# Masks in one pass, diagonals on ScalarE, and another order of x products, x1 tiles, sigmoids and weight sums, in the adjacency stage of an attention and expert kernel

## The chip, the cores and the metric

The kernel runs on one core of a Trainium2 chip. The core has five engines that run side by side and wait for each other by semaphores: TensorE (PE, matrix products), VectorE (DVE), ScalarE (ACT), GpSimd (POOL) and SyncE (SP, here only a queue that issues DMAs). The metric is the device time of one execution in microseconds (us). Before the change it is 526.06 us in the median of three runs (521.16 to 527.73).

## What is computed

Four batches of 512 tokens, 512 features (x) and 128 context features. First an adjacency is learnt from the context and added to x with a layer norm of x itself; then a mixture of eight experts with ternary weights is added.

```python
def _L0_xattn_ref(h, adj_raw, Wq, Wk, gamma_raw):
    ...
    sim = jnp.einsum('bhnd,bhmd->bnm', Q, K) / (jnp.sqrt(jnp.float32(d)) * H)
    k = max(1, int(n * TOP_K_RATIO))
    topk_vals = jax.lax.top_k(sim, k)[0]
    threshold = topk_vals[:, :, -1:]
    sparse_mask = (sim >= threshold).astype(sim.dtype)
    A_learned = jax.nn.sigmoid(sim) * sparse_mask
    A_learned = (A_learned + jnp.swapaxes(A_learned, -1, -2)) * 0.5
    gamma = jax.nn.sigmoid(gamma_raw)
    return (1.0 - gamma) * adj_raw + gamma * A_learned
...
x = x + _L0_xattn_ref(ctx_512, _layernorm(x, axis=-1), ...)
x = x + _L0_ffn_ref(_layernorm(x, axis=-1), ...)
```

The expert part takes the two best of eight experts per token; each expert's gate, up and down weights (1024 x 512 each, 24 matrices in all) are scaled by their mean magnitude and rounded to -1, 0 or 1.

## The kernel before

Tokens lie in 16 tiles of 128 rows, four to a batch. The program is written out by hand for each engine, and each engine works its list in order; only semaphores bind the lists together.

**Opening.** TensorE projects the context to Q and K and makes the similarities `sim` (16 tiles of 128x512); ScalarE scales them by SIM_SCALE as it copies them (L745). VectorE takes statistics and searches for each row's threshold by four rounds of counts (L1018), with the rounding of weights in between.

**Weights beside it.** The 24 weight matrices come in one by one on SP's queue into four stages. ScalarE's `magnitude(n)` (L731) sums a matrix's magnitudes, TensorE's `weight_sums(g)` (L532) adds the sums of a group of matrices over the partitions, VectorE's `weight_scales(g)` (L937, L939) makes the scales from them, and then ScalarE (L738) or VectorE (L945) rounds each matrix and VectorE clips it (L951). A kept matrix is written to DRAM from POOL's queue. In the adjacency stage the groups are (13, 14), (15, 16), (17, 18), (19, 20), named by their first member; batch b has group 13 + 2b, of which VectorE rounds the first member and ScalarE the second.

**Adjacency, batch by batch (the stage that the change is about).**
- VectorE, `thresholds(b)`: for each of four tiles a mask of what lies above the searched value (L1096, the value LOWEST where it does), an addition of the similarities (L1101), the eight largest of the rest (L1105), and from them the exact threshold `thr`. It works in two halves of two tiles. Then `weight_scales`, then `adjacency(b)` (L1115), which multiplies the sigmoids in `sig` by the mask of the threshold, then `rounded`, statistics of the batch before (L1066, L1074, L1075), clips, and `row_scales(b + 1)` (L1082): four 128x128 diagonals of the scales a1, by which TensorE multiplies x.
- ScalarE: `sigmoids(b)` (L765), then `x1_rows(b - 1)`: x1 tiles out of PSUM (L770, `x1_out`), copies of transposed x1 (L778, `copy_x1T`), the DMA that stores the batch's x1 (L789); then a rounding and two magnitudes for the next group. A first x1 tile needs nothing but TensorE's adjacency products; the sigmoids wait for those too, since `sig` is read by them.
- TensorE: `weight_sums`, then per tile `x_term` (L565, diagonal times x), `transposes` of the batch before (L588) and `logits` (L596), then `adjacency_term(b)` (L575, L577). `x_term(b, t)` needs the x1 tile t of the batch before to be out of its bank; `transposes(i)` needs x1 tile i; `logits(i)` needs ScalarE's copy of it.

**After it** come the second layer norm, the router, the placing of the tokens, and the experts' loop over 39 tiles of 128 token rows, which the change does not touch.

Of the kernel before, what the change touches and what calls it, by code (L numbers as in the profile page):

```python
# [19 lines left out]
P = 128  # L20
# [33 lines left out]
def build(nc, x, ctxT, wqT, wkT, gamma, routerT, gateT, upT, downT, out):  # L54
# [32 lines left out]
    ARENA = 13392  # L87
    SIM_SCALE = 1.0 / (float((D // 4) ** 0.5) * 4)

# [9 lines left out]
    with ctx:  # L99
# [3 lines left out]
        def sem(name):  # L103
            return ctx.enter_context(nc.semaphore(name))
# [161 lines left out]
        s_sig = sem("sigmoids_ready")  # L266
        s_adj = sem("adjacency_ready")
        s_diag = sem("row_scales_ready")
        s_diag_used = sem("row_scales_used")
# [247 lines left out]
        def _(pe):  # L517
# [86 lines left out]
            for b in range(1, B):  # L604
                weight_sums(group(13 + 2 * b))
                for t in range(RT):
                    x_term(b, t)
                    transposes(RT * (b - 1) + t)
                    if t:
                        logits(RT * (b - 1) + t - 1)  # L610
                logits(RT * b - 1)
                adjacency_term(b)
            for t in range(RT):
# [104 lines left out]
        def _(act):  # L718
# [43 lines left out]
            def sigmoids(b):  # L762

                for t in range(RT):
                    nc.scalar.activation(sig[:, t, :], sim[:, RT * b + t, :], ACT.Sigmoid).then_inc(s_sig, 1)  # L765

# [14 lines left out]
            def x1_rows(b):  # L781

                first = RT * b
                x1_out(first)
                for t in range(1, RT):
                    x1_out(first + t)
                    copy_x1T(first + t - 1)
                act.wait_ge(s_x1, first + RT)
                act.dma_start(sums[b * N:(b + 1) * N, :].rearrange("(t p) h -> p t h", p=P),  # L789
                              x_all[:, first:first + RT, :]).then_inc(s_x1_stored[b], 16)  # L790
                copy_x1T(first + RT - 1)

            rounded(12)
            magnitude(14)
            act.wait_ge(s_searched, 2)
            sigmoids(0)
            rounded(14)
            magnitude(15)
            magnitude(16)
            for b in range(1, B):  # L800
                act.wait_ge(s_x1p, RT * b)
                sigmoids(b)
                x1_rows(b - 1)
                rounded(14 + 2 * b)
                if b < B - 1:
                    magnitude(15 + 2 * b)
                    magnitude(16 + 2 * b)
            nc.scalar.activation(g_rest_exp[:, :], g_sig[:, :], ACT.Exp)
            x1_rows(B - 1)
            magnitude(21)  # L810
# [62 lines left out]
        def _(dve):  # L873
# [108 lines left out]
            chain(V.tensor_tensor(nw[:, 0, 0, :], mean[:, 0, :], rstd[:, 0, :], ALU.mult))  # L982
            chain.note(V.tensor_scalar(b1[:, :], nw[:, 0, 0, :], g_rest[:, :], -1.0, ALU.mult, ALU.mult))
            sim_stats(3)
# [91 lines left out]

            def row_scales(b):

                if b >= 2:
                    dve.wait_ge(s_diag_used, b - 1)  # L1080
                for t in range(RT):
                    chain.note(V.tensor_scalar(diag[b % 2][:, t, :], ident_f[:, :], a1[:, RT * b + t:RT * b + t + 1],  # L1082
                                               None, ALU.mult))
                chain.settle()
                V.engine_nop().then_inc(s_diag, 1)

            def thresholds(b):
# [4 lines left out]
                for half in range(2):  # L1092
                    marks = []
                    for t in (2 * half, 2 * half + 1):
                        i = RT * b + t
                        chain.note(V.tensor_scalar(below[t % 2], sim[:, i, :], now[:, 0, i:i + 1], LOWEST,  # L1096
                                                   ALU.is_gt, ALU.mult))
                        marks.append(chain.n)
                    for t in (2 * half, 2 * half + 1):
                        chain.after(marks[t % 2])  # L1100
                        chain.note(V.tensor_tensor(below[t % 2], below[t % 2], sim[:, RT * b + t, :], ALU.add))  # L1101
                        marks[t % 2] = chain.n
                    for t in (2 * half, 2 * half + 1):
                        chain.after(marks[t % 2])
                        chain.note(V.max(m8[:, t, :], below[t % 2]))  # L1105
                    chain.settle()
# [10 lines left out]

            row_scales(0)
            thresholds(0)
# [4 lines left out]
            clip(13)  # L1124
            row_scales(1)
            clip(14)
            for b in range(1, B):
                chain.restart()
                thresholds(b)
                weight_scales(group(13 + 2 * b))  # L1130
                adjacency(b)
                rounded(13 + 2 * b)
                x1_stats(b - 1)
                x1_ends(b - 1)
                clip(13 + 2 * b)
                if b < B - 1:
                    row_scales(b + 1)
                clip(14 + 2 * b)
# [255 lines left out]
```

## Time and profile before

| | us |
|---|---|
| median of three runs | 526.06 (521.16 to 527.73) |
| the profiled execution's own time | 524.02 |
| its span, first to last instruction | 522.3 |
| busy: PE / DVE / ACT / POOL | 346.1 / 441.4 / 355.1 / 133.9 |
| mean granted TensorE clock | 0.826 of 2.4 GHz |
| chain that ended last | PE 35%, DVE 23%, issue 14%, DMA 13%, ACT 8% |

Times of rows are microseconds from the start of the span unless marked ns. A line number is that of the kernel before. The tensor named `arena` holds several tiles: in this stage the sigmoids, the diagonals, x and the masked similarities; `arena_w` holds the similarities and weights; `bank` is PSUM. The adjacency stage lies between about 136 and 230 us; the experts' loop begins at about 268 us. A float32 matmul of the program shows as two matmuls in the trace, so four x products read x8.

### The profile page before, as it was taken

Reading aid. Unit: us, or ns where it says so; the run is one execution under the profiler, and the core shown is the slowest. Engines: PE = TensorE matmul, PEld = TensorE weight load, DVE = VectorE, ACT = ScalarE, POOL = GpSimd, SP = SyncE. Lnnn points to the kernel's source line nnn. Section 1 sums busy time; section 2 is a strip of 40 time slices with the busy share of each in tenths; the row PEclk is TensorE's granted clock in tenths of the full one; section 3 lists DMA queues with packets and bytes.
Section 4 is the critical chain, followed back from the end, with each engine's and each line's share of the span. In section 5 each row is a group of like instructions: output and inputs, shape, how many; then the busy total and the mean of one; then the engine's idle time right before and its main releaser. Section 6 shows DMA issues by size and latency. Waiting matters only on the chain.

```text
span 522.3 us, 7802 instructions
## 1 busy us (share of the span) xinstructions
PE 346.1 (66%) x1940; PEld 193.5 (37%) x1940; DVE 441.4 (85%) x1045; ACT 355.1 (68%) x424; POOL 133.9 (26%) x118
## 2 busy tenths in 40 slices
PE   5920000000288696961358999999999999999970
PEld 2410000000155464751324555444544555555430
DVE  5889997989799999988898888888878888888850
ACT  3689295655785958758646777767767777777740
POOL 6000100000010000000061434445444554554231
PEclk9975555555598888985559999999999999999995
DMA  6999999999949978350419966757765545444323
GB/s 188 379 429 345 380 376 402 408 408 407 398 168 424 418 285 334 105 219 1 164 45 387 337 151 175 163 116 205 212 169 121 85 69 83 70 65 76 44 41 40
DMA packets 24661, 116.10 MB, mean 222 GB/s; under 512 B 2929, under 2 KB 5233, under 8 KB 17713
## 3 DMA queue, kind: packets, MB, share of 16 engines
q1 hardware_dynamic: 12288, 76.74, 38.9%
q0 software_dynamic: 10224, 34.71, 26.9%
q10 hardware_dynamic: 2112, 4.19, 2.2%
q8 instruction: 20, 0.33, 0.3%
q14 instruction: 17, 0.13, 0.1%
HBM read 79.81 MB, written 35.83 MB: 221 GB/s over the span
## 4 chain that ended last, share of the span: by engine, by line
PE 35%; DVE 23%; issue 14%; DMA 13%; ACT 8%; POOL 4%; DVEq 0%; POOLq 0%; SPq 0%; ACTq 0%
PE bank L667 16%; PE bank L687 8%; DMA rounded_weights<-w_out 6%; DVE arena L1018 5%; ACT w_junk L731 3%; DMA arena<-x_in 3%; PE bank L565 3%; DVE w_out L945 3%; POOL arena L493 3%; DVE w_out L951 2%; DMA out<-arena,tile_tokens 2%; PE bank L677 2%; POOL out L501 1%; PE bank L588 1%; PE bank L596 1%
## 5 line engine op out<-in xcount | busy, mean ns | idle before, releaser
L667 PE MATMUL bank<-arena_w,arena 128*128 x624 | 142.9, 383 | 1.5 <-issue 1.3
L501 POOL DMA_INDIRECT out<-arena,tile_tokens x39 | 69.2, 1774 | 119.2 <-DMA out<-arena,tile_tokens 105.9
L731 ACT ACTIVATE w_junk<-arena_w 128x4096 int8<-128x4096 f32 x24 | 86.7, 3612 | 6.5 <-DMA arena_w<-upT_in 5.8
L667 PEld LDWEIGHTS bank<-arena_w,arena 128*128 128x128 bf16 x624 | 60.1, 99 | 68.2 <-issue 5.4
L532 PE MATMUL bank<-abs_part,ones_f 128*128 128x1 f32 (+2 forms) x36 | 9.4, 330 | 102.5 <-DVE wscale L939 58.0
L687 PE MATMUL bank<-arena_w,arena 128*128 x312 | 73.7, 379 | 1.4 <-ACT arena L836 1.3
L826 ACT ACTIVATE arena<-bank 128x512 f32<-128x512 f32 x78 | 46.7, 598 | 39.2 <-PE bank L667 39.2
L1286 DVE TENSOR_TENSOR arena<-bank,arena 128x512 f32<-128x512 f32 x78 | 53.6, 688 | 23.1 <-ACT arena L830 22.9
L493 POOL DMA_INDIRECT arena<-token_rows,tile_tokens x39 | 45.3, 1161 | 83.2 <-DMA token_rows<-arena 63.6
L484 POOL DMA_DIRECT2D rounded_weights<-w_out x18 | 10.3, 576 | 177.6 <-DVE w_out L951 177.4
L1293 DVE TENSOR_REDUCE arena<-arena 128x1 f32<-128x1024 f32 x39 | 47.6, 1220 | 4.0
L830 ACT ACTIVATE arena<-arena 128x512 f32<-128x512 f32 x78 | 49.2, 631 | 2.5
L738 ACT ACTIVATE w_out<-arena_w,wscale 128x4096 int16<-128x4096 f32 x7 | 26.0, 3709 | 34.2 <-DVE wscale L939 34.2
L532 PEld LDWEIGHTS bank<-abs_part,ones_f 128*128 128x128 f32 x36 | 8.2, 284 | 104.8 <-issue 64.9
L1018 DVE TENSOR_SCALAR_CACHE_REDUCE arena<-arena_w,now 128x512 f32<-128x512 f32 x64 | 44.2, 743 | 0.1
L844 ACT ACTIVATE arena<-bank,arena 128x512 f32<-128x512 f32 x39 | 26.8, 687 | 22.7 <-DMA out<-arena,tile_tokens 17.6
L836 ACT COPY arena<-bank 128x1024 bf16<-128x1024 bf16 x39 | 38.8, 995 | 2.1 <-PE bank L677 2.1
L687 PEld LDWEIGHTS bank<-arena_w,arena 128*128 128x128 bf16 x312 | 29.1, 98 | 29.5 <-issue 2.2
L1297 DVE TENSOR_SCALAR arena<-arena 128x1024 f32<-128x1024 f32 x39 | 30.5, 781 | 1.4
L945 DVE TENSOR_SCALAR w_out<-arena_w,wscale 128x4096 int16<-128x4096 f32 x11 | 25.9, 2352 | 5.2 <-DMA rounded_weights<-w_out 4.7
L1300 DVE TENSOR_SCALAR arena<-arena 128x1024 bf16<-128x1024 f32 x39 | 27.1, 696 | 2.2
L565 PE MATMUL bank<-arena 128*128 128x512 f32 x32 | 24.1, 864 | 7.1 <-ACT arena L770 7.1
(218 smaller groups left out, 584.7 us busy)
## 6 DMA issues: line engine op xcount, KB each, us to landing
rounded_weights<-w_out POOLq DMA_DIRECT2D x18, 1024.0 KB, 10.5
arena_w<-gateT_in SPq DMA_DIRECT2D x8, 2048.0 KB, 12.0
arena_w<-upT_in SPq DMA_DIRECT2D x8, 2048.0 KB, 9.9
arena_w<-downT_in SPq DMA_DIRECT2D x8, 2048.0 KB, 12.3
arena_w<-rounded_weights SPq DMA_DIRECT2D x12, 1024.0 KB, 7.5
arena_w<-rounded_weights SPq DMA_DIRECT2D x12, 512.0 KB
arena<-x_in SPq DMA_DIRECT2D x4, 1024.0 KB, 7.4
out<-arena ACTq DMA_DIRECT2D x4, 1024.0 KB, 8.5
```

The source lines that it names most:

```text
L493: pool.indirect_dma_start(xr_f[i % ROWS_AHEAD], None, rows_dram[:, :], bass.IndirectOffsetOnAxis(ap=tile_tokens[:, i:i + 1], axis=0)).then ...
L501: pool.indirect_dma_start(sums[:, :], bass.IndirectOffsetOnAxis(ap=tile_tokens[:, i:i + 1], axis=0), y_sb[i % 2], None, compute_op=ALU.add ...
L565: last = nc.tensor.matmul(bank[2 + t][:, :], diag[b % 2][:, t, :], x_all[:, b * RT + t, :], start=True, stop=False)
L667: last = nc.tensor.matmul(bank[2 * hf + m][:, :], xT[par][:, k, :], slot_w[:, bass.ds(at + (m * WLEN + k * I + hf * 512), 512)], start=(k ...
L687: last = nc.tensor.matmul(bank[6 + par][:, :], aT[par][:, k, :], slot_w[:, bass.ds(at + (2 * WLEN + k * H), H)], start=(k == 0), stop=(k = ...
L731: nc.scalar.activation(w_junk[:, :], stage[stage_of[n]], ACT.Abs, accum_out=abs_part[:, n:n + 1]).then_inc(s_abs, 1)
L826: nc.scalar.activation(relu_sb[hf], bank[2 * hf][:, :], ACT.Relu).then_inc(s_act_order, 1)
L830: nc.scalar.activation(sq_sb[hf], relu_sb[hf], ACT.Square).then_inc(s_sq, 1)
L945: V.tensor_scalar(rounded_int(n), stage[stage_of[n]], wscale[:, n:n + 1], 1.0, ALU.mult, ALU.min).then_inc(s_w8[stage_of[n]], 1)
L1018: chain.note(V.tensor_scalar(junk[i % RT], sim[:, i, :], now[:, 0, i:i + 1], None, ALU.is_gt, ALU.add, accum_out=now[:, 1, i:i + 1]))
L1286: V.tensor_tensor(act_sb[:, hf * 512:(hf + 1) * 512], bank[2 * hf + 1][:, :], sq_sb[hf], ALU.mult).then_inc(s_act, 1)
L1293: chain(V.tensor_reduce(top, act_sb, AX.X, ALU.max, apply_absolute_value=True))
```

## The change

The similarities are scaled by a further 2^-40, which ScalarE's sigmoid undoes by its own scale. So a mask of ones that is subtracted from the similarities pushes what lies above the searched value below all others, and one VectorE instruction takes the place of mask and addition. The diagonals go from VectorE to ScalarE, where they stand before the sigmoids of batch 0, behind them, and behind the copies of batches 1 and 2, with a new semaphore for the scales a1 and b1. ScalarE makes the four x1 tiles of a batch, then stores them, and only then the next sigmoids and the four copies. TensorE makes its four x products in a row, then transposes and logits, and `weight_sums` comes behind these. On VectorE `weight_scales` comes behind `adjacency(b)` in batches 1 to 3.

```diff
-    SIM_SCALE = 1.0 / (float((D // 4) ** 0.5) * 4)
+    SHRUNK = 2.0 ** -40
+    SIM_SCALE = SHRUNK / (float((D // 4) ** 0.5) * 4)
...
             for b in range(1, B):
-                weight_sums(group(13 + 2 * b))
                 for t in range(RT):
                     x_term(b, t)
+                for t in range(RT):
                     transposes(RT * (b - 1) + t)
                     if t:
                         logits(RT * (b - 1) + t - 1)
                 logits(RT * b - 1)
+                weight_sums(group(13 + 2 * b))
                 adjacency_term(b)
...
-                    nc.scalar.activation(sig[:, t, :], sim[:, RT * b + t, :], ACT.Sigmoid).then_inc(s_sig, 1)
+                    nc.scalar.activation(sig[:, t, :], sim[:, RT * b + t, :], ACT.Sigmoid,
+                                         scale=1.0 / SHRUNK).then_inc(s_sig, 1)
...
                 first = RT * b
-                x1_out(first)
-                for t in range(1, RT):
+                for t in range(RT):
                     x1_out(first + t)
-                    copy_x1T(first + t - 1)
                 act.wait_ge(s_x1, first + RT)
                 act.dma_start(sums[b * N:(b + 1) * N, :].rearrange("(t p) h -> p t h", p=P),
                               x_all[:, first:first + RT, :]).then_inc(s_x1_stored[b], 16)
-                copy_x1T(first + RT - 1)
+
+            def copies(b):
+
+                for t in range(RT):
+                    copy_x1T(RT * b + t)
+
+            def row_scales(b):
+
+                act.wait_ge(s_coefs, 1)
+                if b >= 2:
+                    act.wait_ge(s_diag_used, b - 1)
+                for t in range(RT):
+                    diagonal = nc.scalar.mul(diag[b % 2][:, t, :], ident_f[:, :], a1[:, RT * b + t:RT * b + t + 1])
+                diagonal.then_inc(s_diag, 1)
 
             rounded(12)
             magnitude(14)
+            row_scales(0)
             act.wait_ge(s_searched, 2)
             sigmoids(0)
+            row_scales(1)
             rounded(14)
             magnitude(15)
             magnitude(16)
             for b in range(1, B):
-                act.wait_ge(s_x1p, RT * b)
+                x1_rows(b - 1)
                 sigmoids(b)
-                x1_rows(b - 1)
+                copies(b - 1)
+                if b < B - 1:
+                    row_scales(b + 1)
                 rounded(14 + 2 * b)
                 if b < B - 1:
                     magnitude(15 + 2 * b)
                     magnitude(16 + 2 * b)
...
-            chain.note(V.tensor_scalar(b1[:, :], nw[:, 0, 0, :], g_rest[:, :], -1.0, ALU.mult, ALU.mult))
+            V.tensor_scalar(b1[:, :], nw[:, 0, 0, :], g_rest[:, :], -1.0, ALU.mult, ALU.mult).then_inc(s_coefs, 1)
...
-                        chain.note(V.tensor_scalar(below[t % 2], sim[:, i, :], now[:, 0, i:i + 1], LOWEST,
-                                                   ALU.is_gt, ALU.mult))
+                        chain.note(V.scalar_tensor_tensor(below[t % 2], sim[:, i, :], now[:, 0, i:i + 1], sim[:, i, :],
+                                                          ALU.is_gt, ALU.subtract, reverse1=True))
                         marks.append(chain.n)
-                    for t in (2 * half, 2 * half + 1):
-                        chain.after(marks[t % 2])
-                        chain.note(V.tensor_tensor(below[t % 2], below[t % 2], sim[:, RT * b + t, :], ALU.add))
-                        marks[t % 2] = chain.n
...
-            row_scales(0)
             thresholds(0)
             weight_scales(group(13))
             adjacency(0)
             rounded(13)
             clip(12)
             clip(13)
-            row_scales(1)
             clip(14)
             for b in range(1, B):
                 chain.restart()
                 thresholds(b)
+                adjacency(b)
                 weight_scales(group(13 + 2 * b))
-                adjacency(b)
                 rounded(13 + 2 * b)
                 x1_stats(b - 1)
                 x1_ends(b - 1)
                 clip(13 + 2 * b)
-                if b < B - 1:
-                    row_scales(b + 1)
                 clip(14 + 2 * b)
```

For the last batch ScalarE keeps the old turns of x1 tile and copy.

TensorE's list at the start of batch 1, behind batch 0's adjacency products, before (L532 is the weight sum, L565 an x product, L588 a tile's transposes, L596 a tile's logits, L575 and L577 adjacency products):

```order
L532 MATMUL bank<-abs_part,ones_f 128x2
L565 MATMUL bank<-arena 128x512
L588 MATMUL bank<-ident_f,arena 128x128 x4
L565 MATMUL bank<-arena 128x512
L588 MATMUL bank<-ident_f,arena 128x128 x4
L596 MATMUL bank<-router_c,arena 128x8 x4
L565 MATMUL bank<-arena 128x512
L588 MATMUL bank<-ident_f,arena 128x128 x4
L596 MATMUL bank<-router_c,arena 128x8 x4
```

(The fourth tile's product, transposes and logits, the logits of the last tile and the adjacency products follow.)

The same place after the change (line numbers are those of the changed kernel: L567 an x product, L590 transposes, L598 logits, L534 the weight sum, L577 the first adjacency product):

```order
L567 MATMUL bank<-arena 128x512 x4
L590 MATMUL bank<-ident_f,arena 128x128 x8
L598 MATMUL bank<-router_c,arena 128x8 x4
L590 MATMUL bank<-ident_f,arena 128x128 x4
L598 MATMUL bank<-router_c,arena 128x8 x4
L590 MATMUL bank<-ident_f,arena 128x128 x4
L598 MATMUL bank<-router_c,arena 128x8 x8
L534 MATMUL bank<-abs_part,ones_f 128x2
L577 MATMUL bank<-arena,g_ident 128x512
```

The x products stand together, and the weight sum has moved from the front of the batch to behind the last logits.

VectorE's list for batch 1 after the change (L1112 the fused mask, L1117 the eight largest, L1127 the adjacency, L963 and L965 the weight scales, L971 the rounding, L1092 to L1101 statistics of the batch before):

```order
L1112 SCALAR_TENSOR_TENSOR arena<-arena_w,now 128x512 x2
L1117 MAX m<-arena 128x8 x2
L1119 TENSOR_TENSOR pick<-pick,m 128x32
L1120 TENSOR_REDUCE thr<-pick 128x4
L1127 SCALAR_TENSOR_TENSOR arena<-arena_w,thr,arena 128x512 x4
L963 TENSOR_SCALAR wmean<-bank 128x2
L965 RECIPROCAL wscale<-wmean 128x2
L971 TENSOR_SCALAR w_out<-arena_w,wscale 128x4096
L1092 BN_STATS st<-arena 128x6 x4
```

Before, the weight scales stood ahead of the adjacency; the rounding and all behind it stand after the weight scales in both.

## Rows read from the trace of the kernel before

**Rows 1.** Chain that ended last, in order of time: start us, us, what.

```profile
156.20 2.08 ACT arena L765 x4
...
164.31 0.96 PE bank L565 x2
...
168.42 3.71 ACT w_out L738
...
185.22 1.67 PE bank L565 x2
...
192.23 3.71 ACT arena_w L738
...
203.34 2.08 ACT arena L765 x4
...
206.14 2.05 PE bank L565 x2
```

**Rows 2.** Busy time by stretch: length, PE, PEld, DVE, ACT, POOL, PEclk, DMA share, GB/s.

```profile
137.00:221.00 84.00, 65.79 (x325) 44.82 (x326) 82.67 (x130) 63.15 (x59) 3.98 (x6) 0.85 0.77 299
...
159.00:160.00 1.00, 1.00 (x2) 0.50 (x3) 1.00 (x3) 0.43 (x1) 0.00 (x0) 0.71 1.15 492
...
210.00:211.00 1.00, 1.00 (x5) 0.46 (x4) 1.00 (x1) 0.25 (x1) 0.00 (x0) 0.69 0.00 0
```

**Rows 3.** Waits, 135 to 232 us: who waited for whom, us, times, longest.

```profile
DVE st L1066 <- ACT arena L770: 1.4, 2, 0.9
...
DVE arena_w L951 <- ACT arena_w L738: 0.3, 1, 0.3
```

**Rows 4.** Timeline of ScalarE: start, us, engine, line, operation, out<-in.

```profile
140.08 2.17 ACT L765 ACTIVATE arena<-arena_w 128x512 f32<-128x512 f32 x4
145.09 3.71 ACT L738 ACTIVATE w_out<-arena_w,wscale 128x4096 int16<-128x4096 f32 x1 [2.84 <-DVE wscale L939]
...
158.19 1.24 ACT L770 ACTIVATE arena<-bank,b 128x512 f32<-128x512 f32 x2
...
165.75 0.42 ACTq L789 DMA_DIRECT2D out<-arena  x1
...
216.09 3.71 ACT L738 ACTIVATE arena_w<-arena_w,wscale 128x4096 int16<-128x4096 f32 x1
```

**Rows 5.** Timeline of VectorE, the same columns.

```profile
136.54 0.87 DVE L1082 TENSOR_SCALAR arena<-ident_f,a 128x128 f32<-128x128 f32 x4 [2.20 <-issue]
...
137.56 0.88 DVE L1096 TENSOR_SCALAR arena<-arena_w,now 128x512 f32<-128x512 f32 x2
138.36 1.28 DVE L1101 TENSOR_TENSOR arena<-arena,arena_w 128x512 f32<-128x512 f32 x2
139.56 1.28 DVE L1105 MAX8 m<-arena 128x8 f32<-128x512 f32 x2
...
144.64 0.16 DVE L937 TENSOR_SCALAR wmean<-bank 128x2 f32<-128x2 f32 x1
...
144.91 2.72 DVE L1115 SCALAR_TENSOR_TENSOR arena<-arena_w,thr,arena 128x512 f32<-128x512 f32 x4
...
209.25 2.35 DVE L945 TENSOR_SCALAR arena_w<-arena_w,wscale 128x4096 int16<-128x4096 f32 x1
...
229.88 0.19 DVE L912 TENSOR_TENSOR nw<-st 128x16 f32<-128x16 f32 x1
```

**Rows 6.** Timeline of TensorE, the same columns.

```profile
140.85 6.12 PE L565 MATMUL bank<-arena 128*128 128x512 f32 x8
147.69 1.12 PE L575 MATMUL bank<-arena,g_ident 128*128 128x512 f32 x2 [0.72 <-DVE arena L1115]
...
156.25 0.38 PE L532 MATMUL bank<-abs_part,ones_f 128*128 128x2 f32 x2 [1.30 <-ACT w_junk L731]
...
224.24 1.04 PE L588 MATMUL bank<-ident_f,arena 128*128 128x128 f32 x8
...
228.19 1.90 PE L596 MATMUL bank<-router_c,arena 128*128 128x8 f32 x16
```

More of the change, by code:

```diff
@@ L267, in build @@
         s_adj = sem("adjacency_ready")
+        s_coefs = sem("x_coefs_ready")
         s_diag = sem("row_scales_ready")
@@ L808, in _ @@
             nc.scalar.activation(g_rest_exp[:, :], g_sig[:, :], ACT.Exp)
-            x1_rows(B - 1)
+            for t in range(RT):
+                x1_out(RT * (B - 1) + t)
+                if t:
+                    copy_x1T(RT * (B - 1) + t - 1)
+            act.wait_ge(s_x1, TT)
+            act.dma_start(sums[(B - 1) * N:T, :].rearrange("(t p) h -> p t h", p=P),
+                          x_all[:, TT - RT:TT, :]).then_inc(s_x1_stored[B - 1], 16)
+            copy_x1T(TT - 1)
             magnitude(21)
@@ L1075, in x1_ends @@
                 chain.note(V.tensor_reduce(x1_min[:, tiles], x_all[:, tiles, :], AX.X, ALU.min))
[L1077 to L1085, printed above, removed]
             def thresholds(b):
```

## The prediction

> **What bounds the kernel now.** I read the chain of waits in order of time first, to see which engines the time of this stage runs through. From batch to batch the chain is ScalarE's and TensorE's: four sigmoid tiles (L765), an x1 tile, then TensorE's ping-pong of x products (L565), transposes (L588) and logits with ScalarE's copies, then ScalarE's rounding (L738) and two magnitudes (L731). The rounding starts at 168.42, 192.23 and 216.09, 23.8 us a turn; from its start to the next sigmoids it is 203.34 - 192.23 = 11.11 us [rows 1, 4]. Second, the engines' busy time over the stage: VectorE works 82.67 of 84 us, TensorE 65.79 and ScalarE 63.15 [rows 2]. So there are two near bounds: VectorE has hardly a gap, and ScalarE with TensorE forms a loop that is no shorter. Third, the waits: VectorE waits 1.4 us (twice) for x1 tiles and 0.3 us for ScalarE's rounding, all at the stage's end [rows 3]. That end is what counts: VectorE's last statistics give way to the second layer norm at 229.88 [rows 5], and what follows (router, ranks, gather, then experts in which TensorE is back to back) is a serial chain that the diff leaves alone. I take it that each microsecond by which 229.88 moves moves the kernel's end.
>
> **VectorE's work.** Per half batch a pair of masks starts at 137.56, its additions at 138.36, the maxima at 139.56: 0.80 and 1.20 us, so 4.0 per batch for both halves. The fused instruction is not in the trace with a subtraction, but L1115 is the same form on the same shape, four in 2.72 us. Saved: 4.0 - 2.7 = 1.3 per batch. The four diagonals took 0.87, say 0.9 [rows 5]. Together 2.2 per batch, 8.8 us of VectorE's time in four batches. Bounds for the fused one: 0.60 each like the addition (1.6 saved), and 1.0 each, the mask and the addition it replaces, with nothing saved; as the walk below leaves VectorE idle, neither end moves the sum. The factor of 2^-40 is a power of two: the search, its flags and its durations stay as they are.
>
> **Diagonals on ScalarE.** No 128x128 scaling of ScalarE with a column of scales is in this stage. Four in a row cost at least the 0.87 that VectorE took [rows 5] and at most the 2.17 of four activations of 512 columns [rows 4]; a quarter of the columns puts it near the low end, I take 1.2. The Trainium skill ("ScalarE: Activation LUTs", What ACT_TABLE_LOAD costs) prices an activation at 186 ns + 0.833 ns a column + 93 ns for a pointer operand, with 93 ns overlapped; as an estimate from that page four of them take 1.27 us and the sum would be 0.1 us higher. The similarities (L745) are scaled by the same call without a table load of their own. The added wait for s_coefs is over before the search begins.
>
> **The walk, batch 0.** VectorE reaches adjacency(0) at 144.91 - 0.9 - 1.3 = 142.7 and ends it at 145.4 [rows 5]. ScalarE has its magnitude done at 140.08, adds 1.2 (141.3), so TensorE starts x products at about 141.4 in place of 140.85, and after the same 6.12 us is free at 147.5. Before, it began the adjacency products at 147.69, after waiting 0.72 us for VectorE [rows 4, 6]. So of VectorE's 2.2 us only 0.2 arrive. Those products took until 156.25 - 1.30 = 154.95, 7.26 us [rows 6]; now until 154.75. ScalarE: sigmoids 141.3 to 143.4, second diagonals to 144.6, rounding from there in place of 145.09 [rows 4], the x1 stage of batch 0 at 156.20 - 0.5 = 155.7.
>
> **The walk, batches 1 to 3.** From ScalarE's free time to TensorE's first x product pass 206.14 - 205.42 = 0.72 us, the sigmoids (203.34 + 2.08) no longer ahead of it [rows 1]. Then come four x products in a row. At full clock a pair of matmuls is 0.96 [rows 1]. What comes behind them now stands in the trace as the last batch's tail: transposes from 224.24, last logits from 228.19 for 1.90, hence 5.8 us [rows 6]. And here is the new wait: weight_sums stands behind the logits, VectorE's weight_scales waits for it, and ScalarE's rounding and all of VectorE's later work for that. The sum takes 0.38 [rows 6], weight_scales 144.91 - 144.64 = 0.3 [rows 5]: 6.5 us from the first transpose to the rounding. Beside TensorE's part ScalarE makes four x1 tiles (two take 1.24), issues the store (0.42 on its queue) and makes four sigmoids (2.1): about 5.0 us, ready as the first transpose ends [rows 4]. The next diagonals follow the copies, while the sum is not there yet. All this costs nothing; if the diagonals took 2.17 they would stick out by some 0.5 us a batch. Moved too: the x1 store is issued about 7 us earlier than 165.75 [rows 4], in a stretch with time to spare before anyone reads its semaphore; SP's weight loads hang on the roundings, VectorE's now late by 3 to 6 us, while the magnitudes that read them stand most of a batch later in ScalarE's list.
>
> Batch 1: x products from 156.4, TensorE idle only since 154.75; before, the clock fell in the slice 159 to 160 (mean 0.71) after a pause from 154.95 [rows 2, 6], so I take the high level: 156.4 + 3.84 = 160.25, rounding at 166.75 (was 168.42), next x1 stage at 177.85. VectorE, through with adjacency(1) at about 161.5, idles until 166.4.
> Batch 2: x products from 178.6, after a pause of 4.9 us (166.4 + 7.26 = 173.7). Before, with a like pause, products began at 206.14 at 1.2 GHz and the clock rose in the slice 210 to 211 (mean 0.69, so near 210.6): 4.4 us slow; a first pair took 2.05, a second 1.67 [rows 1, 2]. In 4.4 us fit 2.4 pairs, 1.6 more at 0.96: 5.9 us. Rounding at 178.6 + 5.9 + 6.5 = 191.0 (was 192.23), x1 stage at 202.15.
> Batch 3 likewise: 202.9 + 12.4 = 215.3 (was 216.1).
> So ScalarE's loop is 23.5 to 24.3 us a turn, as before (2.1 of sigmoids taken off its path, two more logits, the sum and weight_scales put on), and 0.8 ahead at the end. VectorE though starts its rounding(19) at 215.3, where it was 209.25 [rows 5]: 6.0 later. From there to 229.88 were 20.6 us, less the 1.7 of waits that vanish [rows 3], as ScalarE's x1 tiles are done by 225: 18.9. The stage ends at 234.2.
>
> **Sum.** 234.2 - 229.9 = 4.3 us later. Against the profiled execution's 524.02 that is 528.3; that execution stands 2 us under the median of 526.06, from which it would be 530.4. I forecast 529, 0.6% slower.
>
> **Rivals.**
> *Clock stays high* (chance 0.17). If batches 2 and 3 found TensorE at 2.4 GHz, their x products took 3.84 in place of 5.9, 4.2 us off: no change, about 525. Against it: the pause of 4.9 us, longer than the one before batch 1 (154.95 to 159, with a short sum within it), after which the clock fell [rows 2, 6].
> *VectorE is the bound and gives its 8.8 us* (0.12): 82.67 of 84 busy speaks for it [rows 2], time 517 from the median. It needs weight_sums at TensorE before VectorE is through with adjacency(b), about 5 us earlier than the walk has it; the program order forbids that unless the x stage shrinks to nothing.
> *The slow side* (0.08): TensorE at 1.2 GHz through each x stage to its last logits, since x products now start a stage alone after a pause. Then x products are 2.05 + 3 x 1.67 = 7.1 [rows 1], and the 5.8 behind them about 9, stretched as a product is (1.67 against 0.96): 4.3 us in each of batches 2 and 3 and 6.4 in batch 1, 15 on top of 4.3, so about 545. It passes 2% if the rise comes more than some 8 us after the first x product, where it came after 4.4. The Trainium skill ("TensorE: Matmul & The Clock Gate", What's actually happening) says "the default state is throttled, and activity releases the throttle"; by it a denser stage is released no later than before, which speaks against this rival.
> *The fused mask does not pay, or costs more* (0.08, with the diagonals at their upper bound): VectorE has 3 to 5 idle us a batch in the walk, so up to there nothing; diagonals at 2.17 add 1 + 0.5 + 0.5 = 2 us, 531.
> The forecast itself: 0.55.
>
> **Numbers.** Within the likeliest case batch 1 at the low clock adds 2.1, the diagonals 2, and the runs of before spread from 521.16 to 527.73. The range 521 to 534 takes in the high clock and leaves out VectorE as the bound and the slow side. A change of 2% is 10.5 us, about what a measurement of this kernel can tell from none; even the full 8.8 of VectorE is less. Faster by over 2%: 0.03; slower by over 2%: 0.07; within: 0.90.
>
> **What would show it.** Fused masks at 0.66 to 0.7 each and VectorE's busy time down by 8 to 9 us, yet new idle time ahead of weight_scales of 3 to 5 us a batch, put down to TensorE's sum; ScalarE's roundings near 166.8, 191 and 215; four x products in a row taking 3.8 us in batch 1 and about 6 in 2 and 3; layer norm 2 near 234. If weight_scales waits for nobody, or VectorE's last statistics end before 229, the forecast is wrong at its core; if they end at 234 and the kernel is no slower, the fixed tail was not fixed.

## The result, and the profile after

| | before | after |
|---|---|---|
| median of 17 runs each, us | 526.10 | 531.27 |
| the profiled execution: own time, span | 524.02, 522.3 | 534.85, 533.1 |
| adjacency stage in the profiled execution | 95.8 | 100.1 |
| from there to the span's end | 292.4 | 296.7 |
| busy DVE / ACT / PE | 441.4 / 355.1 / 346.1 | 432.2 / 359.8 / 349.5 |

After over before is 1.0109, 95% interval 1.0075 to 1.0143, so about 5.7 us slower (4 to 7.5). The chip has a slower state, whose executions the ratios leave out and the medians hold; of the profiled executions only that of e4 below was in it. Forecast were 529 and a stage 4.3 us longer. The stage is measured here and below from VectorE's conversion of the search's last flags (134.09 before, 136.31 after) to the first operation of layer norm 2 (229.88 and 236.42).

VectorE does 9.2 us less and the kernel is slower. The page's busy times and its chain by engine, of after:

```profile
PE 349.5 (66%) x1914; PEld 196.8 (37%) x1940; DVE 432.2 (81%) x1013; ACT 359.8 (67%) x440; POOL 133.4 (25%) x118
...
PE 37%; DVE 21%; DMA 16%; issue 12%; ACT 8%; POOL 3%; SPq 0%; POOLq 0%; ACTq 0%; DVEq 0%
```

The stretch of [rows 2] after the change (length, PE, PEld, DVE, ACT, POOL, PEclk, DMA share, GB/s):

```profile
137.00:221.00 84.00, 66.21 (x317) 45.49 (x318) 66.79 (x94) 69.53 (x75) 5.59 (x6) 0.83 0.77 306
```

VectorE fell from 82.67 to 66.79 of 84 us. That is 15.9 us, more than the 8.8 which its list lost; the rest is work that it had not reached by 221. The waits of after, 137 to 238 us (who waited for whom, us, times, longest), say where it stood:

```profile
DVE wmean L963 <- PE bank L534: 11.2, 3, 4.4
...
ACT arena_w L741 <- DVE wscale L965: 3.1, 2, 2.1
```

The first did not exist before: the weight scales (L963) wait for the weight sum (L534) in each of batches 1 to 3. The chain that ended last, in order of time, batches 2 and 3:

```profile
190.88 1.84 PE bank L598 x16
192.72 0.43 PE bank L534 x2
193.37 0.18 DVE wscale L965
193.67 3.57 issue
...
214.76 1.84 PE bank L598 x16
216.60 0.43 PE bank L534 x2
217.26 0.18 DVE wscale L965
217.53 2.35 DVE arena_w L971
```

Where [rows 1] went from ScalarE's copies straight into ScalarE's rounding, the chain now goes last logits, weight sum (L534), weight scales, rounding. In the last batch it turns into VectorE's list at 217.53 and stays there to the end. (The "issue" of 3.57 us is ScalarE's rounding, which the chain passes over.)

VectorE's timeline after, the answer to [rows 5] (start, us, engine, line, operation, out<-in, count, idle time before and its releaser):

```profile
136.31 0.17 DVE L1065 CAST flags_i<-bank 128x16 int32<-128x16 f32 x1 [0.62 <-PE bank L558]
...
138.85 1.41 DVE L1112 SCALAR_TENSOR_TENSOR arena<-arena_w,now 128x512 f32<-128x512 f32 x2
140.18 1.28 DVE L1117 MAX8 m<-arena 128x8 f32<-128x512 f32 x2
...
162.18 2.74 DVE L1127 SCALAR_TENSOR_TENSOR arena<-arena_w,thr,arena 128x512 f32<-128x512 f32 x4 [3.12 <-ACT arena L768]
169.28 0.16 DVE L963 TENSOR_SCALAR wmean<-bank 128x2 f32<-128x2 f32 x1 [4.36 <-PE bank L534]
...
193.17 0.16 DVE L963 TENSOR_SCALAR wmean<-bank 128x2 f32<-128x2 f32 x1 [3.55 <-PE bank L534]
...
217.06 0.16 DVE L963 TENSOR_SCALAR wmean<-bank 128x2 f32<-128x2 f32 x1 [3.32 <-PE bank L534]
...
217.53 2.35 DVE L971 TENSOR_SCALAR arena_w<-arena_w,wscale 128x4096 int16<-128x4096 f32 x1
...
236.42 0.19 DVE L938 TENSOR_TENSOR nw<-st 128x16 f32<-128x16 f32 x1
```

A pair of fused masks takes 140.18 - 138.85 = 1.33 us from start to start. The rounding of the last batch starts at 217.53; it was 209.25. From it to layer norm 2 are 18.9 us.

ScalarE's timeline after, the answer to [rows 4]:

```profile
143.12 1.26 ACT L805 ACTIVATE arena<-ident_f,a 128x128 f32<-128x128 f32 x4
...
161.44 2.19 ACT L768 ACTIVATE arena<-arena_w 128x512 f32<-128x512 f32 x4 [0.50 <-ACT arena L774]
...
169.74 3.71 ACT L741 ACTIVATE w_out<-arena_w,wscale 128x4096 int16<-128x4096 f32 x1 [0.95 <-DVE wscale L965]
...
193.63 3.71 ACT L741 ACTIVATE arena_w<-arena_w,wscale 128x4096 int16<-128x4096 f32 x1 [0.95 <-DVE wscale L965]
...
217.52 3.71 ACT L741 ACTIVATE arena_w<-arena_w,wscale 128x4096 int16<-128x4096 f32 x1 [2.13 <-DVE wscale L965]
```

A diagonal set costs 1.26 us. In batches 1 and 2 it stands ahead of a wait that would be there anyway: in batch 3, which makes none, the wait for the scales is 2.13 in place of 0.95.

TensorE's timeline after, the answer to [rows 6]:

```profile
159.35 3.67 PE L567 MATMUL bank<-arena 128*128 128x512 f32 x8 [2.47 <-ACT arena L774]
162.86 1.04 PE L590 MATMUL bank<-ident_f,arena 128*128 128x128 f32 x8
...
168.68 0.57 PE L534 MATMUL bank<-abs_part,ones_f 128*128 128x2 f32 x2
...
169.10 2.05 PE L577 MATMUL bank<-arena,g_ident 128*128 128x512 f32 x2
...
181.56 5.37 PE L567 MATMUL bank<-arena 128*128 128x512 f32 x8 [3.86 <-ACT arena L774]
...
205.46 5.37 PE L567 MATMUL bank<-arena 128*128 128x512 f32 x8 [3.85 <-ACT arena L774]
```

### The profile page after: what moved, and what is told of

The parts are those of the page before. It is cut to its first block, busy times and chain, and to the rows that moved or that the text cites. A ratio compares the mean times of both kernels' runs of the same rounds, so it can differ in the third digit from the quotient of the medians.

```text
span 533.1 us, 7758 instructions
## 1 busy us (share of the span) xinstructions
PE 349.5 (66%) x1914; PEld 196.8 (37%) x1940; DVE 432.2 (81%) x1013; ACT 359.8 (67%) x440; POOL 133.4 (25%) x118
## 4 chain that ended last, share of the span: by engine, by line
PE 37%; DVE 21%; DMA 16%; issue 12%; ACT 8%; POOL 3%; SPq 0%; POOLq 0%; ACTq 0%; DVEq 0%
PE bank L670 18%; PE bank L690 9%; DMA rounded_weights<-w_out 8%; ACT w_junk L734 5%; DVE arena L1044 4%; DMA arena<-x_in 3%; DMA out<-arena,tile_tokens 3%; PE bank L680 2%; DVE w_out L971 2%; POOL arena L495 2%; PE bank L598 2%; PE bank L567 2%; DVE w_out L977 2%; PE bank L654 1%; POOL out L503 1%
## 5 line engine op out<-in xcount | busy, mean ns | idle before, releaser
L670 PE MATMUL bank<-arena_w,arena 128*128 x610 | 143.1, 385 | 4.3 <-DVE arena L1294 2.3
L503 POOL DMA_INDIRECT out<-arena,tile_tokens x39 | 67.5, 1730 | 126.6 <-DMA out<-arena,tile_tokens 109.3
L534 PE MATMUL bank<-abs_part,ones_f 128*128 128x1 f32 (+2 forms) x36 | 10.1, 350 | 97.3 <-DVE wscale L965 57.9
L690 PE MATMUL bank<-arena_w,arena 128*128 x300 | 71.1, 379 | 2.2 <-ACT arena L862 1.3
L486 POOL DMA_DIRECT2D rounded_weights<-w_out x18 | 11.9, 667 | 183.4 <-DVE w_out L977 183.2
L534 PEld LDWEIGHTS bank<-abs_part,ones_f 128*128 128x128 f32 x36 | 9.2, 315 | 99.0 <-issue 65.6
L971 DVE TENSOR_SCALAR w_out<-arena_w,wscale 128x4096 int16<-128x4096 f32 x11 | 25.9, 2353 | 6.5 <-DMA rounded_weights<-w_out 5.8
L567 PE MATMUL bank<-arena 128*128 128x512 f32 x32 | 19.9, 778 | 10.6 <-ACT arena L774 10.2
## 6 DMA issues: line engine op xcount, KB each, us to landing
rounded_weights<-w_out POOLq DMA_DIRECT2D x18, 1024.0 KB, 11.2
```

The costliest lines, as they stand in the source:

```text
L503: pool.indirect_dma_start(sums[:, :], bass.IndirectOffsetOnAxis(ap=tile_tokens[:, i:i + 1], axis=0), y_sb[i % 2], None, compute_op=ALU.add ...
L670: last = nc.tensor.matmul(bank[2 * hf + m][:, :], xT[par][:, k, :], slot_w[:, bass.ds(at + (m * WLEN + k * I + hf * 512), 512)], start=(k ...
L690: last = nc.tensor.matmul(bank[6 + par][:, :], aT[par][:, k, :], slot_w[:, bass.ds(at + (2 * WLEN + k * H), H)], start=(k == 0), stop=(k = ...
L971: V.tensor_scalar(rounded_int(n), stage[stage_of[n]], wscale[:, n:n + 1], 1.0, ALU.mult, ALU.min).then_inc(s_w8[stage_of[n]], 1)
```

## The experiments

Theory: the late weight sum costs the time, because VectorE's and ScalarE's lists queue up behind weight_scales. Rivals: the diagonals on ScalarE cost it; the masks do not pay; or the clock of TensorE decides, through the pause ahead of the x products. Times are medians of 12 executions (6 for e2 and e4; 17 for after) against runs of before on the same chip; "stage" is the stage of the one profiled execution less the 95.8 of before. No run but e6 does work that neither before nor after has.

| kernel | edit | time, us | ratio to before, 95% | stage |
|---|---|---|---|---|
| after | the change | 531.27 | 1.0109 [1.0075, 1.0143] | +4.3 |
| e1 | after, sum in front | 522.64 | 0.9935 [0.9894, 0.9976] | -4.0 |
| e7 | after, sum behind x products | 522.64 | 0.9944 [0.9907, 0.9981] | -3.0 |
| e2 | before, sum and scales late | 539.45 | 1.0201 [1.0102, 1.0300] | +10.7 |
| e5 | before, diagonals on ScalarE | 530.40 | 1.0074 [1.0033, 1.0114] | +3.9 |
| e3 | before, masks | 526.17 | 0.9985 [0.9945, 1.0025] | -3.2 |
| e10 | e3 again | 526.64 | 0.9958 [0.9916, 1.0001] | -0.7 |
| e8 | e1, TensorE in old turns | 528.04 | 1.0028 [0.9984, 1.0073] | +2.4 |
| e4 | e1, diagonals on VectorE | 521.29 | 0.9893 [0.9835, 0.9952] | -4.4 |
| e11 | e4 again | 524.37 | 0.9967 [0.9931, 1.0004] | -5.1 |
| e6 | e4 and idle products | 521.51 | 0.9893 [0.9849, 0.9937] | -5.1 |
| e9 | after, statistics ahead of the scales | 530.60 | 1.0078 [1.0033, 1.0124] | +1.4 |

**Undo the late sum alone (e1, then e7).**

```diff
             for b in range(1, B):
+                weight_sums(group(13 + 2 * b))
                 for t in range(RT):
                     x_term(b, t)
...
                 logits(RT * b - 1)
-                weight_sums(group(13 + 2 * b))
```

> The changed kernel with one edit undone: TensorE's weight_sums stands in front of a batch's x products again (VectorE's weight_scales stays behind adjacency(b)). Theory (the late sum is the cost): weight_scales waits for nobody; VectorE goes from adjacency(3) straight to its rounding, some 9 us earlier than in the changed kernel; ScalarE's roundings come 1 us earlier per batch (they then wait for its own diagonals only). From the end of magnitude(14) to the second layer norm 84 us, where before has 89.8 and the changed kernel 93.3. Time some 5 us under before, about 521. Rival (the four x products in a row, or the diagonals on ScalarE, are the cost): within 1 us of the changed kernel, about 531. Rival (the stage's gains never arrive): as before, 526.

522.64 us: the one matmul pair in front makes the kernel 1.7% faster than after (0.9935 over 1.0109; about 1.2 to 2.3% by the two intervals) and a little faster than before, near the 521 that were expected. ScalarE's roundings in e1, which come 21.1 and 20.0 us after one another where after has 23.9:

```profile
167.73 3.71 ACT L741 ACTIVATE w_out<-arena_w,wscale 128x4096 int16<-128x4096 f32 x1 [0.76 <-DMA rounded_weights<-w_out]
...
188.87 3.70 ACT L741 ACTIVATE arena_w<-arena_w,wscale 128x4096 int16<-128x4096 f32 x1
...
208.82 3.71 ACT L741 ACTIVATE arena_w<-arena_w,wscale 128x4096 int16<-128x4096 f32 x1
```

None of them waits for the scales. The clock gives a part of the gain: TensorE's x products took 3.67 us in all three batches of e1, and 5.37 in two of after. Over the batches that is 3.4 us, of the 8.3 by which e1's stage is shorter. In e7 the sum stands between the x products and the transposes.

```diff
                 for t in range(RT):
                     x_term(b, t)
+                weight_sums(group(13 + 2 * b))
                 for t in range(RT):
                     transposes(RT * (b - 1) + t)
...
-                weight_sums(group(13 + 2 * b))
```

> The changed kernel with weight_sums between the x products and the transposes. Theory (what costs is that transposes and logits stand ahead of the sum): nearly all of e1_sum_first is had, the scales are ready before VectorE is through with adjacency(b); 0.4 us a batch more than e1_sum_first on ScalarE's loop, time 3 us under before or better. Rival (any place behind the x products costs the same): as the changed kernel, 1.1% slower than before.

The same 522.64. So it is not the place at the very front that counts, but that the sum is there before VectorE is through with adjacency(b). In e7 one batch had its x products at 5.16 us after a pause of 4.68; the time did not suffer. Together e7's x products took 1.9 us less than those of after, and its stage 7.3 us less, so the rival of the clock explains a small part at most.

**Move the sum in the kernel before (e2).**

```diff
             for b in range(1, B):
-                weight_sums(group(13 + 2 * b))
                 (x terms, transposes, logits)
+                weight_sums(group(13 + 2 * b))
...
                 thresholds(b)
-                weight_scales(group(13 + 2 * b))
                 adjacency(b)
+                weight_scales(group(13 + 2 * b))
```

> The kernel before with the suspected cause alone: weight_sums behind the logits of the batch, and weight_scales behind adjacency(b); masks, diagonals, x products and x1 tiles as before. Theory: the rounding of ScalarE comes 1.8 us later per batch, VectorE's rounding of the last batch 10 to 12 us later, and the second layer norm follows: +10 us, about 536 (2% slower). Rival (the sum's place costs nothing, TensorE is ahead anyway): within 1 us of before.

2.0% slower (1.0 to 3.0), stage 10.7 us longer. Waits of VectorE in e2, 137 to 233 us:

```profile
DVE wmean L937 <- PE bank L532: 11.3, 3, 5.8
```

11.3 us of this one wait, a stage 10.7 us longer: VectorE was idle for only 1.3 of 84 us before [rows 2], so the wait arrives nearly whole. This is the theory shown without masks, diagonals or a new order of the x products.

**Diagonals alone (e5).**

```diff
             def row_scales(b):
-                    chain.note(V.tensor_scalar(diag[b % 2][:, t, :], ident_f[:, :], a1[...], None, ALU.mult))
+                    diagonal = nc.scalar.mul(diag[b % 2][:, t, :], ident_f[:, :], a1[...])
...
                 sigmoids(b)
                 x1_rows(b - 1)
+                if b < B - 1:
+                    row_scales(b + 1)
                 rounded(14 + 2 * b)
```

> The kernel before with the diagonals on ScalarE alone (two sets around the first sigmoids, then behind the copies of batches 1 and 2). Theory: ScalarE's chain with TensorE sets the roundings, and gets 2.4 us longer ahead of batch 1 and 1.2 in batches 1 and 2: the last x1 tiles come 4.8 us later, time +4 to +5, about 530.5. Rival (VectorE is the bound): 3.8 us off VectorE, time 522 to 526.

530.40, as expected. ScalarE's diagonals and last rounding in e5:

```profile
196.78 1.28 ACT L800 ACTIVATE arena<-ident_f,a 128x128 f32<-128x128 f32 x4
197.96 3.70 ACT L739 ACTIVATE arena_w<-arena_w,wscale 128x4096 int16<-128x4096 f32 x1
...
221.13 3.71 ACT L739 ACTIVATE arena_w<-arena_w,wscale 128x4096 int16<-128x4096 f32 x1
```

That rounding was at 216.09 [rows 4]: 5.0 us later, of which this execution was 1.1 late from the start of the stage. The 3.9 that are left are those of the stage. They are less than four sets at 1.26, and not the sets alone: counted from the flags, ScalarE also finished its last magnitude ahead of the stage 1.9 us later than in before (143.08 - 135.23 against 140.08 - 134.09). The price of the edit is that of the ratio, 0.3 to 1.1%. VectorE, relieved of 0.9 a set, waits for ScalarE's roundings, as in batch 2:

```profile
201.69 1.23 DVE L965 TENSOR_SCALAR arena_w<-arena_w 128x4096 bf16<-128x4096 int16 x1 [2.36 <-ACT arena_w L739]
```

So ScalarE with TensorE was the bound of before, with VectorE close behind, and sets that are hidden in batches 1 and 2 of after cost 0.7% where nothing hides them.

**Masks alone, twice (e3, e10).**

```diff
-  V.tensor_scalar(below[t % 2], sim[:, i, :], now[:, 0, i:i + 1], LOWEST, ALU.is_gt, ALU.mult)
-  V.tensor_tensor(below[t % 2], below[t % 2], sim[:, RT * b + t, :], ALU.add)
+  V.scalar_tensor_tensor(below[t % 2], sim[:, i, :], now[:, 0, i:i + 1], sim[:, i, :],
+                         ALU.is_gt, ALU.subtract, reverse1=True)
```

> The kernel before with the one-pass masks (and the similarities' scale with the sigmoid's) alone. Theory (ScalarE with TensorE sets the turn, VectorE only at its start and end): VectorE loses 1.3 us a batch, the scales of group 13 and so ScalarE's second rounding come 1.3 us earlier, the rest of VectorE's 5.3 us turns into waiting; time 1.3 to 2 us under before. Rival (VectorE is the bound): all 5.3 us arrive, 1% faster.

> The kernel of e3_masks_only again, for a second trace: there the stage was 3.2 us shorter than in before, and the time only 0.15% with an interval that holds nothing as well as 0.5%. Theory: the scales of group 13 come 1.3 us earlier and ScalarE's loop with them, the rest is the clock level in batch 1, which differs from run to run: stage 1.3 to 3.5 us shorter, time 0.2 to 0.5% under before.

0.9985 and 0.9958, both intervals touching 1. VectorE gives up 1.3 us a batch, 5.3 in all, and by the ratios 0.8 and 2.2 arrive (at most 4.4 by the wider interval). Rows of ScalarE's and VectorE's timelines in e3 show where it ends:

```profile
215.93 3.71 ACT L739 ACTIVATE arena_w<-arena_w,wscale 128x4096 int16<-128x4096 f32 x1
...
219.67 1.23 DVE L953 TENSOR_SCALAR arena_w<-arena_w 128x4096 bf16<-128x4096 int16 x1 [1.20 <-ACT arena_w L739]
```

VectorE's wait for ScalarE's rounding grew from 0.3 [rows 3] to 1.20. That rounding was at 216.09 before, but e3 entered the stage 3.0 us later (flags at 137.12, 134.09 before), so counted from there it came 3.2 us earlier, and in e10 (219.07, flags at 137.72) 0.7: just what the stages lost. From ScalarE's last rounding to layer norm 2 are 13.8 us in before, e3, e10 and e5 alike, while VectorE reached its own last rounding 4.8 and 3.5 us earlier in e3 and e10 (207.51 and 209.37). So the stage's end hangs on ScalarE's rounding there, and with e5 this refutes "VectorE is the bound and gives its 8.8 us". ScalarE's first rounding of the stage came 1.2 and 1.35 us earlier, as the theory has it; the turns behind it gained another 2.0 in e3 and lost 0.7 in e10, whose stage so fell short of the 1.3 to 3.5 that were expected.

**The order of TensorE (e8).** e1 with the old turns, an x product and then a tile's transposes.

```diff
                 for t in range(RT):
                     x_term(b, t)
-                for t in range(RT):
                     transposes(RT * (b - 1) + t)
```

> e1_sum_first with TensorE's old turns of x product, transposes and logits (ScalarE keeps x1 tiles, sigmoids, copies). It prices the four x products in a row. Theory: the third and fourth x product then stand behind logits that wait for ScalarE's copies, which wait for the sigmoids: 1.4 us in batch 1 and 0.7 in 2 and 3 longer, some 2.8 us over e1_sum_first. Rival (their order is worth nothing): as e1_sum_first.

A miss in size: 528.04, by the ratios 0.9% or some 5 us above e1, stage 6.4 us longer, where 2.8 was expected. TensorE's timeline in e8, the first and the third x product of batch 2 and the first logits:

```profile
182.91 1.10 PE L567 MATMUL bank<-arena 128*128 128x512 f32 x2 [0.28 <-ACT arena L773]
...
187.66 1.32 PE L598 MATMUL bank<-router_c,arena 128*128 128x8 f32 x8 [1.93 <-ACT arena L781]
188.84 2.05 PE L567 MATMUL bank<-arena 128*128 128x512 f32 x2
```

The third starts 5.9 us after the first and runs at 1.2 GHz; in a row, four are over in 3.67. The logits ahead of it waited 1.93 us for ScalarE's copy, which now stands behind four x1 tiles and four sigmoids, so x products that could run are queued behind a wait. VectorE gets the delay through the sigmoids, for which its adjacency waits twice as long as in e1. The rows of e1 and e8:

```profile
DVE arena L1127 <- ACT arena L768: 5.6, 4, 3.1
DVE arena L1126 <- ACT arena L767: 11.2, 4, 3.9
```

How much of the 6.4 is the queueing and how much the clock was not taken apart. No run takes ScalarE's new order back too. That the new order is what makes e1 faster than before is an inference: masks alone gain 0.2 to 0.4%, diagonals alone lose 0.7%, and e1, with both, gains 0.65%.

**Diagonals back on VectorE (e4, e11), and the clock held up (e6).** e4 and e11 are the same kernel: e1 with row_scales in VectorE's list as before. e6 adds 14 products of 128 columns into a free stretch of a bank, ahead of the sum in batches 2 and 3; their results are not used.

```diff
-            row_scales(0)        (ScalarE's list)
+            row_scales(0)        (VectorE's list)
...
             for b in range(1, B):
+                if b > 1:
+                    keep_warm()      (e6 only)
                 weight_sums(group(13 + 2 * b))
```

> As e1_sum_first, and the diagonals on VectorE again (so: masks in one pass, x products and x1 tiles first, sum first). Theory: ScalarE's loop loses its 1.2 us of diagonals per batch and 2.4 ahead of batch 1, VectorE's gains 0.95 and becomes the bound at some 21 us a batch; stage 82 to 83 us, time 1 to 2 us under e1_sum_first, about 519.5. Rival (diagonals on ScalarE are hidden, VectorE's relief counts): 2 to 4 us slower than e1_sum_first.

> The kernel of e4_sum_first_diag_dve again, the fastest so far with e6_warm. Theory: 1% under before, stage 90.7 to 91.5 us after the flags in place of 95.8, and VectorE is the bound: next to no waits of VectorE but the sigmoids' and a kept matrix on its way to DRAM.

> e4_sum_first_diag_dve with 14 idle products (ones by identity, 128x128, into unused columns of the logits' bank, read by nobody) on TensorE ahead of batches 2 and 3, in its pause. Theory on the clock: four x products of batches 2 and 3 take 3.7 us in place of 5.4 us, as the granted clock does not fall; ScalarE's loop gains 1.7 us in each, VectorE is then the bound and 1 to 2 us of it arrive: 520. If the clock falls all the same, x products stay at 5.4 us and the time is that of e4_sum_first_diag_dve.

e4 came out at 0.9893, its repetition at 0.9967; their intervals overlap, from 0.9931 to 0.9952, and e1's lies across both. Where the diagonals stand makes no difference that these runs show once the sum is early. Expected were 519.5 for e4 and 1% for e11, which gained 0.3%. In e6 the x products took 3.67 us in every batch:

```profile
198.76 3.67 PE L567 MATMUL bank<-arena 128*128 128x512 f32 x8 [0.26 <-ACT arena L781]
```

They did so in e11 too, without idle products, so e6 does not show that these held the clock up. There is no gain over e4 (521.51 and 521.29). What ScalarE waits for next is in e11's timeline:

```profile
169.08 3.71 ACT L741 ACTIVATE w_out<-arena_w,wscale 128x4096 int16<-128x4096 f32 x1 [2.97 <-DMA rounded_weights<-w_out]
```

The rounding waits 2.97 us for the write of a kept matrix out of the buffer that it fills.

**Statistics in the wait (e9).**

```diff
                 adjacency(b)
+                x1_stats(b - 1)
                 weight_scales(group(13 + 2 * b))
                 rounded(13 + 2 * b)
-                x1_stats(b - 1)
                 x1_ends(b - 1)
```

> The changed kernel with VectorE's four statistics of the batch before (2.4 us, they need no scales) put between adjacency(b) and weight_scales, into the 3.3 to 4.4 us that it waits for the sum there. Theory (the end is set by what stands behind the wait on VectorE's own list in the last batch): the sum is still waited for, ScalarE's roundings stay where they are, and the stage ends 2.4 us earlier than in the changed kernel, 97.7 us after the flags in place of 100.1; time about 528, 0.5% over before. Rival (ScalarE's late roundings alone set the end): as the changed kernel, 1.1% over before.

The waits in e9, VectorE for the sum:

```profile
DVE wmean L963 <- PE bank L534: 8.3, 3, 4.3
```

8.3 in place of 11.2 us, and the stage 97.2, where 97.7 was expected. But the time is 530.60, 0.8% above before (0.3 to 1.2), where 0.5% was expected, and its interval overlaps that of after. Whether filling the wait helps is open; it does not cure it.

## Why the prediction held, and where its steps missed

- **The new wait.** As forecast, VectorE's weight_scales waits for the sum, 4.36, 3.55 and 3.32 us; 3 to 5 were forecast. e1, e7 and e2 show that this wait is the cause, undone in after and made in before. Not forecast was VectorE's wait of 3.12 us for the sigmoids ahead of adjacency(1); it costs nothing, since the sum came later still.
- **The walk.** ScalarE's magnitude ended at 143.12, 3.04 us behind the 140.08 of before, an offset from ahead of the stage. Less that offset its roundings are at 166.7, 190.6 and 214.5, forecast 166.75, 191.05 and 215.3. The terms: fused masks 1.33 a pair (1.35), diagonals 1.26 a set (1.2), x products 3.67 in batch 1 (3.84) and 5.37 in the others (5.9), first transpose to last logits 5.8 (5.8), from the first transpose to the rounding 169.74 - 162.86 = 6.9 (6.5). The last term was 0.4 short, since the sum and its passing on took 1.06 us in place of 0.7. From the first x product to the first transpose passed 3.5 us in batch 1 and 5.2 in the others, where 3.84 and 5.9 were put. The two errors cancel in batch 1 and leave the last rounding 0.8 early.
- **The slow stretch.** Forecast were 4.4 us at 1.2 GHz from the first product of batch 2. The granted clock was 0.56, 0.50, 0.50 and 0.73 in the four slices from 182 to 186, which is 3.4 us; the products began at 181.56, still at 2.4 GHz. Missed as well: the adjacency products behind the sum took 8.6 us in place of 7.26, their first 2.05 at 1.2 GHz, so the pause ahead of batch 2 was 3.86 and not 4.9. Nothing waited for them.
- **A price that rows only bounded.** The diagonals had 0.87 and 2.17 as bounds and measured 1.26. The Trainium skill ("ScalarE: Activation LUTs", What ACT_TABLE_LOAD costs) gave an estimate of 1.27 (its figures come to 1.26); the trace agrees.
- **The stage's end.** From VectorE's last rounding 18.9 us, forecast 18.9. The stage grew by 100.1 - 95.8 = 4.3, forecast 4.3. That this agrees to a tenth is luck: counted from the flags ScalarE was 0.8 us late at the stage's start (3.04 against 2.22), and the walk behind it 0.8 short. ScalarE's rounding ahead of the stage was held by the write of a kept matrix in after, by the scales in before:

```profile
135.90 3.71 ACT L741 ACTIVATE w_out<-arena_w,wscale 128x4096 int16<-128x4096 f32 x1 [7.41 <-DMA rounded_weights<-w_out]
132.87 3.71 ACT L738 ACTIVATE w_out<-arena_w,wscale 128x4096 int16<-128x4096 f32 x1 [6.95 <-DVE wscale L939]
```

- **The tail.** "Each microsecond by which 229.88 moves moves the kernel's end" was the step that held least well. 5.7 us measured against 4.3 of the stage: 4.3 lies within the interval (4 to 7.5), so the 1.4 between them are not settled. The profiled execution is 10.8 us longer than that of before: 2.2 ahead of the stage, 4.3 in it, 4.3 behind. The part behind it, which no kernel here alters, lay between 291.0 and 296.7 us in all traces but e4's, with 296.7 in after and 292.4 in before. So a single pair of spans could not have told the effect of this change. The stage's start lay between 133.7 and 137.7 us; the two traces of the kernel with the masks alone had 137.1 and 137.7. Whether an edit moves it is open. And 529 was set between two starting points, 528.3 and 530.4: it is 2.9 us over the median of before, about half of what was measured, where the stage's sum says 4.3.
- **The rivals.** "Clock stays high" would have given 3.84 in batches 2 and 3; it was 5.37 in after, although 3.67 did occur in e1 with its shorter pause. "The slow side" is refuted: the high level was back within the four products, and the transposes behind them took 1.04 us for eight in all three batches. Its price was also too low: 5.8 us stretched by 1.67 over 0.96 is 10.1 and not 9, so it would have given about 549. The Trainium skill ("TensorE: Matmul & The Clock Gate", What's actually happening) says that activity releases the throttle; in the x products it did, from 0.50 in the slice 184 to 185 to 1.00 in 186 to 187. "VectorE the bound" is refuted by e3, e10 and e5. "The masks do not pay" is refuted as a price (1.33 a pair against 2.0), yet nearly true of the time of e3; that its 531 is what after took is chance, as the diagonals were at 1.26 and not at the bound of 2.17.

The time moved by less than 2% because the parts offset each other: e1 shows 0.65% faster for everything but the late sum, and the late sum takes back 1.7%.

## What to carry to other kernels

Before moving a small product behind other work on an in-order engine, list what stands behind its reader on the reader's engine: 0.4 us of TensorE held back two rounding lists and cost 1.7%. An engine that is 98% busy is not the bound if its gaps open as soon as it gets faster (e3, e5), though a wait put into its list arrives nearly whole (e2); look at who it waits for once it is faster. When a change has a good part and a bad one, take them apart: here the change without its late sum (e1, e7) is 0.6% faster than before, and the versions of it with VectorE's diagonals 0.3 to 1.1% (e11, e4, e6).

## What was not expected of the hardware

The granted clock fell where TensorE had been busy. In batch 1 of after it was at the high level (2.4 GHz) for the x products and up to 168, and then at 1.2 GHz for some 3 us in the midst of unbroken work, as again from 192.4 in batch 2 (columns as in [rows 2]; the clock is the first number behind POOL's):

```profile
163.00:168.00 5.00, 4.74 (x44) 4.50 (x42) 1.92 (x3) 3.16 (x8) 0.00 (x0) 1.00 0.98 401
168.00:169.00 1.00, 1.00 (x9) 1.00 (x8) 0.00 (x0) 0.78 (x3) 0.00 (x0) 0.73 1.15 477
169.00:170.00 1.00, 1.00 (x3) 0.58 (x3) 0.58 (x3) 0.26 (x1) 0.00 (x0) 0.50 0.94 391
...
172.00:173.00 1.00, 1.00 (x7) 0.68 (x6) 1.00 (x3) 1.00 (x1) 0.00 (x0) 1.00 0.16 61
```

And the length of a pause alone did not settle the level behind it. In e9, TensorE's timeline:

```profile
179.05 6.47 PE L567 MATMUL bank<-arena 128*128 128x512 f32 x8 [5.21 <-ACT arena L774]
...
203.73 3.67 PE L567 MATMUL bank<-arena 128*128 128x512 f32 x8 [3.55 <-ACT arena L774]
```

3.67 us after 3.55 of pause there, 5.37 after 3.86 in after, 5.16 after 4.68 in e7. A forecast of one batch's x products is uncertain by 1.5 to 3 us for that reason.

The writes of kept matrices became a wait of the roundings that fill their buffers, in batch 1: none in before, after, e2 and e9, but 0.2 to 3.0 us in e1, e3, e5 to e8, e10 and e11, e5 with its slower loop among them. What makes a write late there was not tried.
